# Residual row, LayerNorm tail and reciprocal roots of the mixed blocks redistributed over the engines

## The diff under test

- `p_y` now holds the second product only. The two pairs of identity matmuls and the one-row bias matmul are gone from `output`.
- GpSimd makes the row x1r = x1n * ln1_g + (ln1_b + b2) in two operations; VectorE adds it to `p_y` into `yn`, and takes the statistics from there. `p_y` is free after that addition.
- GpSimd also does the last three operations of a block (`finish`: times ln2_g, plus ln2_b, into `res`), in halves 7, 8 and 9 (before: 7, 7 and 8), and they no longer carry the degree root; `x2` multiplies `res` by it in its own addition, for every block.
- The square roots of both LayerNorms are gone. VectorE makes both reciprocal roots at once (`both_roots`, two columns): a seed from the bits of the number, three Newton steps and the negated mean, twelve small chained operations.
- On ScalarE, Gelu and the queries' Relu/Exp stand in halves 5 and 7, in turn by even and odd blocks, where both stood in half 5; `normalised_y` moves from half 5 to 6, `normalised_t` from 7 to 8, `x1_transposed` from 9 to 10, `x_normalised` from 10 to 11, and VectorE's `queries` from 9 to 10.
- `x1_turned`, `output_made` and `Y_AT` move by one half (8 to 9), `A_AT` from 10 to 11.
- The edge lists' loads on GpSimd are issued at fixed steps among its new operations. Some router tiles move to other memory; ln1_g and b2 are broadcast to all partitions at the start, and ln1_b a little later.

```diff
@@ -51,6 +51,7 @@
 ROW = C + 3
 NOWHERE = 1 << 17
 EPS = 1e-5
+SEED = float(0x5f3759df)
 EPS_ATTN = 1e-6
...
@@ -156,8 +157,7 @@
         w1t_sb = sb("w1t_sb", [P, CH, C])
         w2t_sb = sb("w2t_sb", [P, CH, C])
         wq_sb = sb("wq_sb", [P, CH, 3 * C])
-        bias_b = {k: sb("bc_" + k, [P, C]) for k in ("gb", "ln2g", "ln2b")}
-        b2row = sb("b2row", [1, C])
+        bias_b = {k: sb("bc_" + k, [P, C]) for k in ("gb", "ln2g", "ln2b", "ln1g", "b2")}
         cols = {k: sb("col_" + k, [P, CH]) for k in ("b1", "ln1g", "ln1b")}
         v1 = sb("v1", [P, 2, CH, P + 2])
...
@@ -889,10 +887,12 @@
         p_kv = p_q[:].rearrange("p a c -> p (a c)")
         p_kk = [p_nd[:].rearrange("p a c -> p (a c)"), p_y[:]]
         KSTEP = PER // KVB
-        X_AT, Q_AT, Y_AT, A_AT = 0, 4, 8, 10
+        X_AT, Q_AT, Y_AT, A_AT = 0, 4, 9, 11
+        NEWTON = 2 + 3 * 3 + 1
         MIX_STEPS = MIX_PERIODS * SPV
         MOVE_AT, SEL_AT, START_AT, COMBINE_AT, ADD_AT, X2_AT, TURN_AT, COPY_AT, CODE_AT = 0, 2, 4, 5, 7, 8, 9, 11, 13
...
+            sp.dma_start(x1r[:, 1, :], g["ln1b"].rearrange("(a c) -> a c", a=1).broadcast_to([P, C])
+                         ).then_inc(ln1b_in, 16)
...
@@ -1090,6 +1095,55 @@
                 nc.gpsimd.indirect_dma_start(dst_e[:], None, dstR,
                                              bass.IndirectOffsetOnAxis(item_chunk[:, q:q + 1], 0)
                                              ).then_inc(edge_rows, 16)
+
+            def finish(c, n):
+
+                if n == 0:
+                    pool.wait_ge(yn_ok, c + 1)
+                    nc.gpsimd.tensor_tensor(yn[:], yn[:], g["bias_b"]["ln2g"][:], ALU.mult).then_inc(fin, 1)
+                if n == 1:
+                    pool.wait_ge(fin, c * 3 + 1)
+                    nc.gpsimd.tensor_tensor(yn[:], yn[:], g["bias_b"]["ln2b"][:], ALU.add).then_inc(fin, 1)
+                if n == 2:
+                    pool.wait_ge(fin, c * 3 + 2)
+                    nc.gpsimd.tensor_tensor(dyn(res, c), dyn(res, c), yn[:], ALU.add).then_inc(fin, 1)
+
+            def row_scaled(c):
+
+                pool.wait_ge(x1n_ok, c + 1)
+                wait(pool, y_sum, c - 1)
+                nc.gpsimd.tensor_tensor(x1r[:, c % 2, :], x1n[:], g["bias_b"]["ln1g"][:], ALU.mult
+                                        ).then_inc(x1_scaled, 1)
+
+            def row_biased(c):
+
+                pool.wait_ge(x1_scaled, c + 1)
+                nc.gpsimd.tensor_tensor(x1r[:, c % 2, :], x1r[:, c % 2, :], g["bias_b"]["b2"][:], ALU.add
+                                        ).then_inc(x1_row, 1)
+
+            def step(s):
+
+                T, j = divmod(s, SPV)
+                if T % 2 == 1 and j == EDGES_AT and (T + 3) // 2 < NGRP:
+                    edges_of((T + 3) // 2)
+                for q in halves_at(s):
+                    it, k = divmod(q, PER)
+                    c = it - first_mix - 1
+                    if 0 <= c - 2 < NBLK and 7 <= k < 10:
+                        finish(c - 2, k - 7)
+                    if k == 9 and 0 <= c < NBLK:
+                        row_scaled(c)
+                    if k == 10 and 0 <= c < NBLK:
+                        row_biased(c)
+
+            pool.wait_ge(ln1b_in, 16)
+            nc.gpsimd.tensor_tensor(g["bias_b"]["b2"][:], g["bias_b"]["b2"][:], x1r[:, 1, :], ALU.add
+                                    ).then_inc(bias_sum, 1)
+            for q in range(2):
+                edges_of(q)
+            pool.wait_ge(bias_sum, 1)
+            for n in range(LASTSTEP):
+                step(n)
 
             def load_rows(e):
 
...
@@ -1208,15 +1262,9 @@
             def output(b):
 
                 t_.wait_ge(gelu_ok, b * CH + CH)
-                wait(t_, yn_ok, b)
+                wait(t_, y_sum, b)
                 for a in range(CH):
-                    pe.matmul(p_y[:, 0:C], gT[:, a, :], w2t_sb[:, a, :], start=(a == 0), stop=False,
-                              skip_group_check=True)
-                for a in range(CH):
-                    pe.matmul(p_y[:, a * P:(a + 1) * P], x1T[:, a, :], ident[:], start=False, stop=False,
-                              skip_group_check=True)
-                pe.matmul(p_y[:, 0:C], ones_f[0:1, :], g["b2row"][:], start=False, stop=True,
-                          skip_group_check=True)
+                    pe.matmul(p_y[:, 0:C], gT[:, a, :], w2t_sb[:, a, :], start=(a == 0), stop=(a == CH - 1))
 
...
@@ -1455,18 +1503,14 @@
                 s.wait_ge(kr_ok, b + 1)
                 nc.scalar.activation(ke[:, u, :], kr[:], ACT.Exp, scale=-1.0).then_inc(kv_act, 1)
 
-            def std_t(c):
-
-                s.wait_ge(var1, c + 1)
-                nc.scalar.activation(sd1[:], mv1[:, 1:2], ACT.Sqrt, bias=g["eps_ln"][:]).then_inc(std1, 1)
-
             def normalised_t(c):
 
-                s.wait_ge(n1, c * 5 + 5)
+                s.wait_ge(roots, c * NEWTON + NEWTON)
                 if c > 0:
                     s.wait_ge(built, x1_turned(c - 1))
-                nc.scalar.activation(x1n[:], att[:].rearrange("p a c -> p (a c)"), ACT.Identity, scale=r1[:],
-                                     bias=nm1[:]).then_inc(x1n_ok, 1)
+                    s.wait_ge(x1_scaled, c)
+                nc.scalar.activation(x1n[:], att[:].rearrange("p a c -> p (a c)"), ACT.Identity, scale=r12[:, 0:1],
+                                     bias=nm12[:, 0:1]).then_inc(x1n_ok, 1)
 
             def x1_transposed(c):
                 s.wait_ge(built, x1_turned(c))
@@ -1481,15 +1525,10 @@
                     nc.scalar.activation(gT[:, a, :], p_t[:, a, :], ACT.Gelu, bias=g["cols"]["b1"][:, a:a + 1]
                                          ).then_inc(gelu_ok, 1)
 
-            def std_y(c):
-
-                s.wait_ge(var2, c + 1)
-                nc.scalar.activation(sd2[:], mv2[:, 1:2], ACT.Sqrt, bias=g["eps_ln"][:]).then_inc(std2, 1)
-
             def normalised_y(c):
 
-                s.wait_ge(n2, c * 5 + 5)
-                nc.scalar.activation(yn[:], p_y[:, 0:C], ACT.Identity, scale=r2[:], bias=nm2[:]
+                s.wait_ge(roots, (c + 2) * NEWTON + NEWTON)
+                nc.scalar.activation(yn[:], yn[:], ACT.Identity, scale=r12[:, 1:2], bias=nm12[:, 1:2]
                                      ).then_inc(yn_ok, 1)
 
             def x_normalised(b):
@@ -1530,22 +1569,17 @@
                 b = it - first_mix
                 if k == 1 and b < NBLK:
                     x_transposed(b)
-                if k == 2 and 0 <= b - 3 < NBLK:
-                    std_y(b - 3)
-                if k == 4 and 0 <= b - 1 < NBLK:
-                    std_t(b - 1)
-                if k == 5:
-                    if 0 <= b - 3 < NBLK:
-                        normalised_y(b - 3)
-                    if 0 <= b - 2 < NBLK:
-                        gelu(b - 2)
-                    if b < NBLK:
-                        queries(b)
-                if k == 7 and 0 <= b - 1 < NBLK:
+                if k == 5 + 2 * (b % 2) and 0 <= b - 2 < NBLK:
+                    gelu(b - 2)
+                if k == 7 - 2 * (b % 2) and b < NBLK:
+                    queries(b)
+                if k == 6 and 0 <= b - 3 < NBLK:
+                    normalised_y(b - 3)
+                if k == 8 and 0 <= b - 1 < NBLK:
                     normalised_t(b - 1)
-                if k == 9 and 0 <= b - 1 < NBLK:
+                if k == 10 and 0 <= b - 1 < NBLK:
                     x1_transposed(b - 1)
-                if k == 10 and b + 1 < NBLK:
+                if k == 11 and b + 1 < NBLK:
                     x_normalised(b + 1)
 
             def fill(n):
@@ -1853,50 +1887,52 @@
                     t2 = att[:].rearrange("p a c -> p (a c)")
                     nc.vector.tensor_tensor(t2, t2, xn[:, b % 2, :], ALU.add).then_inc(t_add, 1)
 
-            def norm(b, n, src, ready, made, stt, st_sem, mv, var, sd, std, r, nm, tmp, s_n):
-
-                V = nc.vector
+            def norm1(b, n):
+
                 if n == 0:
-                    v.wait_ge(ready, made)
-                    V.bn_stats(stt[:], src).then_inc(st_sem, 1)
+                    v.wait_ge(t_add, b + 1)
+                    V.bn_stats(st1[:], att[:].rearrange("p a c -> p (a c)")).then_inc(s_st1, 1)
                 if n == 1:
-                    v.wait_ge(st_sem, b + 1)
-                    V.bn_aggr(mv[:], stt[:]).then_inc(var, 1)
-                if n == 2:
-                    v.wait_ge(std, b + 1)
-                    V.reciprocal(r[:], sd[:]).then_inc(s_n, 1)
-                if n > 2:
-                    v.wait_ge(s_n, b * 5 + n - 2)
-                if n == 3:
-                    V.scalar_tensor_tensor(tmp[:], mv[:, 1:2], EPS, r[:], ALU.add, ALU.mult).then_inc(s_n, 1)
-                if n == 4:
-                    V.scalar_tensor_tensor(tmp[:], tmp[:], -0.5, r[:], ALU.mult, ALU.mult).then_inc(s_n, 1)
-                if n == 5:
-                    V.scalar_tensor_tensor(r[:], tmp[:], 1.5, r[:], ALU.add, ALU.mult).then_inc(s_n, 1)
```

(98 more changed lines are left out.)

## The computation

```python
xn = _layernorm(x)                                   # 6250 nodes x 256
x = x + relu(gcn(edge_index, xn)) + mix(xn)          # 200000 edges; mix below
x = x + ffn(_layernorm(x))                           # 8 experts, capacity

def mix(x):                                          # linear attention, 8 heads of 32
    q, k, v = split(x @ Wqkv.T); q, k = elu(q) + 1, elu(k) + 1
    kv, ksum = sum_s(k v), sum_s(k)                  # over all nodes
    t = (q kv) / (q ksum + 1e-6)
    x1 = layer_norm(t + x) * ln1_g + ln1_b
    h = gelu(x1 @ W1.T + b1)                         # exact gelu
    y = h @ W2.T + b2
    return layer_norm(y + x1) * ln2_g + ln2_b
```

## Baseline

| what | before |
|---|---|
| measured time, median of 3 (lowest to highest) | 2630.99 us (2625.14 to 2633.06) |
| the profiled execution: its time / its span | 2627.53 us / 2625.8 us |
| TensorE (PE) busy | 2275.9 us, 87% |
| its weight loads (PEld) busy | 1625.5 us, 62% |
| VectorE (DVE) busy | 1712.3 us, 65% |
| ScalarE (ACT) busy | 1362.2 us, 52% |
| GpSimd (POOL) busy | 281.8 us, 11% |
| chain that ended last, share by engine | PE 66%, ACT 10%, DVE 9%, issue 6% |

### Its profile

One profiled execution on the slowest core, in us unless ns is written; L12 is line 12 of the kernel. 1 busy time (PEld: TensorE's weight loads), 2 busy tenths in 40 slices (PEclk: granted clock), 3 DMA queues, 4 the chain that ended last, 5 costly groups with the idle time before them and its releaser, 6 DMA issues.

```text
span 2625.8 us, 41576 instructions
## 1 busy us (share of the span) xinstructions
PE 2275.9 (87%) x14083; PEld 1625.5 (62%) x14083; DVE 1712.3 (65%) x5505; ACT 1362.2 (52%) x2927; POOL 281.8 (11%) x297
## 2 busy tenths in 40 slices
PE   2749999988898888888888888899998986999998
PEld 2635555666565565565555656666665654899897
DVE  3664444666666666666666766676766665688786
ACT  0345444555655555555555656554444443555563
POOL 7110000000000000000000000000000000243442
PEclk7879999998898988899899989899998988999999
DMA  5000000000000000000000000000111002332230
GB/s 169 9 7 3 3 3 3 3 3 3 3 5 3 3 3 3 3 3 3 3 3 5 3 3 3 3 5 27 37 35 29 33 19 78 97 87 89 63 92 14
DMA packets 51711, 63.21 MB, mean 24 GB/s; under 512 B 15648, under 2 KB 43900, under 8 KB 51378
## 3 DMA queue, kind: packets, MB, share of 16 engines
q1 hardware_dynamic: 26674, 28.66, 3.4%
q0 software_dynamic: 10336, 21.41, 3.0%
q10 hardware_dynamic: 14496, 10.53, 1.2%
HBM read 42.43 MB, written 20.92 MB: 24 GB/s over the span
## 4 chain that ended last, share of the span: by engine, by line
PE 66%; ACT 10%; DVE 9%; issue 6%; DMA 1%; ACTq 1%; POOL 0%; DVEq 0%; another core or an unknown queue 0%; POOLq 0%; SPq 0%
PE p_m L1149 24%; PE p_b L1139 12%; PE p_q L1231 3%; PE p_y L1406 3%; PE p_s L1406 3%; PE p_b L1392 3%; PE p_y L1213 3%; ACT L1481 2%; PE p_s L1160 2%; DVE one_edge L1766 2%; PE p_y L1218 2%; ACT adj L1554 1%; PE p_m L1392 1%; DVE one_src L1766 1%; PE p_nd L1392 1%
## 5 line engine op out<-in xcount | busy, mean ns | idle before, releaser
L1149 PE MATMUL p_m<-node_halves,adj 128*128 128x512 f16 x3626 | 1007.3, 396 | 12.5 <-DVE rows_v L1793 10.9
L1554 ACT CAST adj<-p_b 128x392 f16<-128x392 f32 x1184 | 563.1, 485 | 868.5 <-PE p_b L1139 857.4
L1766 DVE TENSOR_TENSOR one_src<-iota,codes 128x512 bf16<-128x512 bf16 x1184 | 499.0, 421 | 649.5 <-PE p_b L1139 638.8
L1139 PE MATMUL p_b<-one_edge,one_src 128*128 128x98 bf16 x4736 | 613.0, 267 | 164.3 <-ACT adj L1554 155.8
L1139 PEld LDWEIGHTS p_b<-one_edge,one_src 128*128 128x128 bf16 x4736 | 459.5, 117 | 418.7 <-issue 200.6
L1149 PEld LDWEIGHTS p_m<-node_halves,adj 128*128 128x128 f16 x3626 | 363.8, 106 | 249.2 <-issue 54.9
L1766 DVE TENSOR_TENSOR one_edge<-iota,codes 128x392 bf16<-128x392 bf16 x1184 | 421.0, 356 | 0.0
L1087 POOL DMA_INDIRECT src_e<-in_srcR,item_chunk x37 | 37.8, 1021 | 1830.6 <-DVEq L1788 1830.4
L1116 POOL DMA_INDIRECT out_dram<-oo,slot_node x64 | 74.6, 1165 | 220.9 <-DVE oo L2169 202.3
L1231 PE MATMUL p_q<-wq_sb,xnT_m 128*128 128x512 f32 x196 | 97.1, 620 | 0.3 <-ACT xnT_m L1441 0.3
L1098 POOL DMA_INDIRECT rows<-node_features,slot_row x64 | 73.2, 1144 | 165.6 <-DVE slot_node L2276 146.6
(11 more groups left out here) (345 smaller groups left out, 3697.1 us busy)
## 6 DMA issues: line engine op xcount, KB each, us to landing
w1raw<-in_w SPq DMA_DIRECT2D x8, 1024.0 KB, 5.4
w2raw<-in_w SPq DMA_DIRECT2D x8, 1024.0 KB
res<-in_x SPq DMA_DIRECT2D x7, 896.0 KB, 7.1
node_features<-res ACTq DMA_DIRECT2D x20, 256.0 KB
out_dram<-res ACTq DMA_DIRECT2D x20, 256.0 KB
out_dram<-res SPq DMA_DIRECT2D x1, 1152.0 KB
fb_b<-in_fb SPq DMA_DIRECT2D x1, 1024.0 KB, 9.3
rows<-node_features,slot_row POOLq DMA_INDIRECT x64, 4.1
```

Source lines behind the costliest of these rows:

```text
L1139: mm = pe.matmul(p_b[n % 2][:, u * HI2:(u + 1) * HI2], one_src[:, n % ONER, :, u], one_edge[:, n % ONER, :, u], start=True, stop=True)
L1149: mm = pe.matmul(p_m[:], adj[:, k % 2, h, :], node16[:, h, :], start=(h == 0), stop=(h == NBLK - 1))
L1554: nc.scalar.copy(adj[:, n // SPV % 2, :, n % SPV * 2 * IB:(n % SPV + 1) * 2 * IB] .rearrange("p h (u r) -> p h u r", r=2), p_b[n % 2][:, 0 ...
L1766: V.tensor_tensor(tile[:, n % ONER], iota4[:, 0:m, :], codes[:, q % 2, a, at:at + IB].rearrange("p (m u) -> p m u", m=1) .broadcast_to([P, ...
```

## Forecast, written ahead of the run

TensorE was taken as the bound where the mixed blocks interleave with edge work; 85 (matmuls) + 80 (copy wait) + 30 (clock) - 15 (new waits) = 180 us saved, likeliest 2450 us, range 2395 to 2525.

## Timing with the edit

Faster: a run takes 6.1% less time than it did.

The changed kernel takes 2468.04 us (median of four runs, 2466.43 to 2471.53), against 2628.06 us before (2624.64 to 2633.06): a ratio of 0.939, 95% interval 0.937 to 0.9413, 160 us less. The profiled span is 2466.7 us.

The account below looks back on a forecast made before the run.

Parts of the forecast that it names:

- the wait for the adjacency copy: TensorE's stand for ScalarE's copy filling the adjacency tile in the mixed blocks: 80 of 132.6 us taken as saved.
- 85 for the matmuls: Identity matmuls and bias row removed from TensorE's queue: 82 us in the window, about 85 us for all 49 blocks.
- 30 for the clock: TensorE's granted clock in the mixing stage: fewer stalls lift it from 0.91 toward 0.94, worth about 30 us.
- a run of ScalarE that begins with the Gelu load: ScalarE's uninterrupted Gelu load, Gelu, Relu, Exp load and Exp, given as behind a typical 2.85 us TensorE wait.
- some 120 us less of ScalarE: Square roots with their load (60.3 us) and half of the Gelu and Exp loads dropped: about 120 us of ScalarE.
- the separation: Gelu and queries two halves of a period apart on ScalarE, so at most one 1.28 us load between two fills.
- The new costs: GpSimd's five operations per block, VectorE's extra addition and twelve tiny operations: 15 us subtracted for new waits, VectorE only two-thirds busy.
- The rival of the prediction: GpSimd delays VectorE's comparisons, Newton chain makes x1 late: TensorE waits 4 us more per block, near 2650 us; slower 0.04.

## Review

### Why the prediction was right, and where its steps were not

**The main cause is the order of work on ScalarE.** Before, ScalarE ran the second LayerNorm's normalisation, a table load, Gelu, Relu, a second load and Exp without an adjacency copy between them, 4.4 us long. TensorE, which can be two steps ahead at most, stood still for that copy (132.6 us in the mixing stage), and behind one such gap of 2.85 us it ran 9 us at a granted clock of 0.50. Cut into windows of one microsecond, the stage had a clock nearer the lower level than the upper in 204 of 1200. The kernel before with nothing but the new order of halves (on ScalarE, and with it some work of TensorE and VectorE one half later), all table loads and all matmuls kept, took 2487.65 us against 2629.05: 141 us less, where the whole change brings 160. Its stage lost 91 us of TensorE's idle time (156 to 65 us) and 50 us of its busy time (1044 to 994 us) for the same matmuls, with the clock from 0.91 to 0.97 (58 of 1059 such windows).

The Trainium skill, page "TensorE: Matmul & The Clock Gate", section "Why this matters for your kernels", warns of long idle gaps between bursts of matmuls, as one of them puts the engine back to its lower clock. The kernel before agrees: 1.00 in the 7 us of unbroken work ahead of the 2.85 us gap, 0.50 behind it.

**The total was right.** 2450 us was forecast, with 2395 to 2525 as range; 2468 us were measured. The direction, the bound (TensorE, held up by ScalarE) and the places of gain were the right ones. That the figure came so near is in part luck, as two terms were wrong by about the same size and in opposite senses. In the changed kernel the wait for the adjacency copy fell by 121 us (132.6 to 11.2 us) where 80 were taken, while TensorE's other idle time rose by 66 us where 15 were taken; so idle time fell by 55 us in all, against 65 in the sum. Busy time fell by 104 us, against 85 for the matmuls and 30 for the clock: 82 us are the rows removed, and the other 22 us go with the clock, which rose to 0.98 and not to 0.94.

**The order was under-priced.** The prediction took 80 us for the wait and 30 us for the clock, 110 us; the order alone is worth 141 us. It spoke of a run of ScalarE that begins with the Gelu load. The normalisation ahead of that load was part of the run: moving it alone one half later, in the kernel before, gave 48 us for 0.56 us of work, more than the 35 us by which the wait fell (132.6 to 97.9 us), since the clock rose from 0.91 to 0.94 too.

**The matmuls were added as if independent, and that step failed.** The prediction counted their 85 us in full beside the other terms. Left out of the kernel before they are indeed worth 81 us. Their rows, 81.7 us there, hold some 15 us of lower clock: with the new order alone they take 66.7 us. And without them the stage's clock, in the fastest of the executions, was 0.95 instead of 0.91 (117 of 1109 one-microsecond windows nearer the lower level, against 204 of 1200), although TensorE's wait for the copy was 132.6 us as before; so the low clock was not set by the stalls alone, and why the low stretches grew shorter is open. Put back into the changed kernel the matmuls cost 37 us: their rows are 64.7 us, and removing them uncovers waits instead, for VectorE's query features (17.2 to 25.6 us) and ScalarE's x1 (1.8 to 16.7 us). Order and matmuls each recover some of the same lost time, 44 us of it (81 less 37), so they can't both be added in full.

**Saved table loads are worth little by themselves.** The prediction named some 120 us less of ScalarE, but put the value in the separation. That holds: square roots and their loads put back into the changed kernel, with Gelu and queries still apart, cost 18 us for 130 us of ScalarE, and TensorE's wait for the copy rose from 11.2 to 18.3 us only. Of the Trainium skill, the page "ScalarE: Activation LUTs", section "What ACT_TABLE_LOAD costs", gives about 1283 ns for the load itself, and every group of loads here has a mean of 1283 ns. It adds a drain of about 1380 ns to each switch; the trace doesn't show that time. In the kernel before, ScalarE's Gelu load starts at 1008.55 us, 0.02 us after the instruction ahead of it, and Gelu starts 0.02 us after the load's end.

**The new costs were named, but VectorE's was sized at next to nothing.** 15 us were subtracted, with VectorE taken to be relieved. Its busy time rose instead, from 797 to 877 us in a shorter stage, because its one-hot comparisons grew from 420 and 355 ns to 468 and 434 ns. With GpSimd's five operations cut to 8 columns they went back to 416 and 355 ns, VectorE's busy time to 779 us, and the kernel's time fell by 20 us. Within the changed kernel's trace, the 119 narrower comparisons that overlap one of GpSimd's 256-wide operations take 793 ns on average, the others 355 ns. The rival of the prediction (GpSimd holds up VectorE's comparisons) was thus a real mechanism, at a tenth of the size that it would have needed. The Trainium skill, page "SBUF — State Buffer", section "Who interferes with whom", says that a VectorE operation on two tensors with both inputs in SBUF contends with GpSimd's reads. The trace agrees: the comparisons, both inputs in SBUF, stretch, while the 17 additions of the PSUM tile `p_s` to `acc` that overlap such a GpSimd operation take 411 ns, and the others 414 ns. All five operations on VectorE gave 2470.99 us against 2468.04, with the comparisons at 416 and 355 ns: the stretch avoided pays for the work taken over.

**How the 160 us split.** The order alone is worth 141 us, the rest of the change on top of it 20. Within that rest the matmuls' 37 and the square roots' 18 are gains measured against the changed kernel, so about 35 us are lost again; 20 of them go back when GpSimd's work is narrow. The other 15 or so, perhaps the chain of twelve small operations, the added row or ScalarE's wait for the roots (56.7 us over 500 to 1550 us), were not isolated and stay open.

### What to carry to other kernels

When one engine feeds another through two buffers, look for its longest run of instructions without a feed, not only for its busy time: here moving a 0.56 us operation out of such a run was worth 48 us, and reordering without removing anything 141 us. Price removed TensorE work at the clock and waits that the other parts of the change leave, and do not add it to the gain of a stall removed just before it. Work moved from VectorE to GpSimd was not free for VectorE here, where both read SBUF; it came out even.

### What the runs showed that was not expected

- Behind a gap of 2.85 us, TensorE's granted clock stood at 0.50 for 9 us; in the stage as a whole, removing 91 us of idle time also removed 50 us of busy time for the same work.
- The same 132.6 us of waits for the copy went with a stage clock of 0.91 with the identity and bias matmuls, and 0.95 without them.
- A bf16 comparison of 0.42 us took 1.50 us in one instance while GpSimd was active, and the mean of the 392-wide one rose from 355 to 434 ns.
- Three table loads a block instead of one, with their square roots, cost 18 us over 49 blocks, although they are 130 us of ScalarE. TensorE's wait for the copy rose by 7 us only; that the second of its two buffers hides a single load is the likely reason, not one tested apart.
